# Expert rows transposed by DMA instead of by TensorE in a cross-attention and mixture-of-experts kernel

### What does this kernel compute?

```python
# x: (1, 4096, 512), ctx: (1, 3202, 512), 16 experts, top 2, capacity 512, hidden 256
def attention(ctx, q):                    # one head of width 512
    kp, vp, qp = ctx @ Wk.T, ctx @ Wv.T + bv, q @ Wq.T + bq
    probs = softmax(qp @ kp.T / sqrt(512))
    return (probs @ vp) @ Wo.T + bo

def ffn(x):
    gate_probs = softmax(x @ w_router)
    top_k_probs, ei = top_k(gate_probs, 2)
    # each expert takes its first 512 rows; all first choices come before the second ones
    expert_inputs = dispatch(x, ei, cap=512)                  # (16, 512, 512)
    h = silu(einsum('enc,ech->enh', expert_inputs, w_gate)) * einsum('enc,ech->enh', expert_inputs, w_fc)
    o = einsum('enh,ehc->enc', h, w_proj)
    return sum_over_k(top_k_probs * o[ei, pos])

x = x + attention(ctx, layernorm(x))
x = x + ffn(layernorm(x))
```

### What was edited?

The PE transposes of the experts' rows, their PSUM tiles `tp` and the copies on ScalarE and VectorE are gone, with the float16 identity. In their place SyncE issues transposing transfers from `rows` to `xTe`: four for expert 0, one for each tile, as soon as its gather has landed, and one of 128 x 4096 float16 (32 blocks of 128 x 128) for each later expert, on the queue of the other loads, behind the load of the weights `raw_g` and `raw_f` of the expert after the next. The next gather into a `rows` buffer waits for the transposing transfer out of it. The freed PSUM gives `po` four tiles instead of two, so the four output tiles of `down` need not wait for the copy of the tile two before; `down` runs in one piece.

```diff
--- before.py
+++ after.py
@@ -84,7 +84,6 @@
             return ctx.enter_context(nc.sbuf_tensor(name, shape, dt))
 
         ident = sb("ident", [P, P], F32)
-        ident16 = sb("ident16", [P, P], F16)
         nhalf = sb("nhalf", [P, 1], F32)
         eps_c = sb("eps_c", [P, 1], F32)
         bo_row = sb("bo_row", [P, D], F32)
@@ -1121,7 +1120,7 @@
     sb, sem = v["sb"], v["sem"]
     w_fc, w_gate, w_proj, out_t = (v[n] for n in ("w_fc", "w_gate", "w_proj", "out_t"))
     x1_dram, rows_dram, eo_dram = (v[n] for n in ("x1_dram", "rows_dram", "eo_dram"))
-    tbl_dram, TW, T, ident, ident16 = v["tbl_dram"], v["TW"], v["T"], v["ident"], v["ident16"]
+    tbl_dram, TW, T, ident = v["tbl_dram"], v["TW"], v["T"], v["ident"]
     D, KT, NT, E, CAP, H = (v[n] for n in ("D", "KT", "NT", "E", "CAP", "H"))
     R12, PP, M12, SE, OH2, tot1 = (v[n] for n in ("R12", "PP", "M12", "SE", "OH2", "tot1"))
     J = CAP // P
@@ -1164,8 +1163,7 @@
         assert PER * 2 * D == P * TW
         tbl = got[0:E * J, 0:2].rearrange("m h a d -> m h (a d)")
         pg = [c_.enter_context(nc.psum_tensor(f"pg{i}", [P, 512], F32)) for i in range(4)]
-        po = [c_.enter_context(nc.psum_tensor(f"po{i}", [P, 512], F32)) for i in range(2)]
-        tp = [c_.enter_context(nc.psum_tensor(f"tp{i}", [P, 2 * KT * P], F16)) for i in range(2)]
+        po = [c_.enter_context(nc.psum_tensor(f"po{i}", [P, 512], F32)) for i in range(4)]
 
         e_const = sem("e_const")
         tbl_in = sem("tbl_in")
@@ -1181,9 +1179,8 @@
         wg_in, wf_in, wp_in = sem("wg_in"), sem("wf_in"), sem("wp_in")
         wgh, wgl = sem("wgh"), sem("wgl")
         wph, wpl = sem("wph"), sem("wpl")
-        id_rdy = sem("id_rdy")
-        tp_pe = sem("tp_pe")
-        xt_act, xt_dve = sem("xt_act"), sem("xt_dve")
+        x0_in = sem("x0_in")
+        x_in = [sem(f"x_in{i}") for i in range(2)]
         u_pe = sem("u_pe")
         th_rdy = sem("th_rdy")
         h_rdy = sem("h_rdy")
@@ -1217,6 +1214,10 @@
                     sp.dma_start(x1s[:, bass.ds(first, XT), :],
                                  x1_dram[bass.ds(first, XT)].rearrange("n p d -> p n d")).then_inc(x1_in, 16)
 
+                def transpose_rows(b):
+
+                    sp.dma_start_transpose(xT[:, b].rearrange("p j h k c -> p (j h k) c"), rows[:, b]).then_inc(x_in[b], 16)
+
                 def step(m, b, before, more_gf, more_p):
                     e = 2 * m + b
                     if more_gf:
@@ -1226,7 +1227,14 @@
                     elif more_p:
 
                         sp.wait_ge(u_pe, 4 * e)
+                    if more_p:
+                        sp.wait_ge(g_in[1 - b], 16 * J * (m + 1))
+
+                    if more_p and isinstance(m, int):
+                        transpose_rows(1 - b)
                     load_x1(XT * e)
+                    if more_p and not isinstance(m, int):
+                        transpose_rows(1 - b)
                     if before:
                         for j in range(J):
                             store(e - 1, j)
@@ -1235,6 +1243,10 @@
                         load_p(e + 1)
 
 
+                for j in range(J):
+                    sp.wait_ge(g0_in[j], 16)
+                    sp.dma_start_transpose(xT[:, 0, j].rearrange("p h k c -> p (h k) c"),
+                                           rows[:, 0, 2 * D * j:2 * D * (j + 1)]).then_inc(x0_in, 16)
                 sp.wait_ge(wgl, 2)
                 load_gf(1)
                 step(0, 0, False, True, True)
@@ -1261,7 +1273,9 @@
 
 
 
-                    wait_for(pool, tp_pe, J * (e - 1))
+                    if e == 1:
+                        pool.wait_ge(x0_in, 16 * J)
+                    wait_for(pool, x_in[e % 2], 16 * ((e - 1) // 2))
                     for j in range(J):
                         pool.indirect_dma_start(rows[:, e % 2, 2 * D * j:2 * D * (j + 1)], None, rows_dram,
                                                 bass.IndirectOffsetOnAxis(ap=gidx[:, e, j:j + 1], axis=0),
@@ -1305,22 +1319,14 @@
                     wait_for(act, h_rdy, 2 * e)
                     act.activation(th[:, h, :], pg[2 * h][:], ACT.Tanh, scale=0.5 / (XN_S * W_S)).then_inc(th_rdy, 1)
 
-                def rows_T(e, j, b):
-                    act.wait_ge(tp_pe, J * e + j + 1)
-                    act.activation(xT[:, b, j].rearrange("p h k c -> p (h k c)"), tp[j % 2][:],
-                                   ACT.Copy).then_inc(xt_act, 1)
-
                 def out_rows(e, j):
                     act.wait_ge(o_pe, J * e + j + 1)
                     wait_for(act, o_out[j], 16 * e)
-                    act.activation(o_sb[:, j, :], po[j % 2][:], ACT.Copy, scale=1.0 / (H_S * W_S)).then_inc(o_ev, 1)
-
-                act.activation(ident16[:], ident[:], ACT.Copy).then_inc(id_rdy, 1)
+                    act.activation(o_sb[:, j, :], po[j][:], ACT.Copy, scale=1.0 / (H_S * W_S)).then_inc(o_ev, 1)
+
                 act.wait_ge(d_rdy, 1)
                 act.activation(tmp2[:, :, 1], tmp2[:, :, 0], ACT.Exp).then_inc(pe2, 1)
                 gf_high(0, 0)
-                rows_T(0, 0, 0)
-                rows_T(0, 2, 0)
 
                 def step(e, b, down, more):
 
@@ -1328,17 +1334,10 @@
                         gf_high(e + 1, 1 - b)
                     gate_tanh(e, 0)
                     gate_tanh(e, 1)
-                    if more:
-                        rows_T(e + 1, 0, 1 - b)
                     p_high(e, b)
                     if down:
-                        out_rows(e - 1, 0)
-                        out_rows(e - 1, 1)
-                    if more:
-                        rows_T(e + 1, 2, 1 - b)
-                    if down:
-                        out_rows(e - 1, 2)
-                        out_rows(e - 1, 3)
+                        for j in range(J):
+                            out_rows(e - 1, j)
 
                 step(0, 0, False, True)
                 step(1, 1, True, True)
@@ -1363,10 +1362,6 @@
                     dve.wait_ge(wph, e + 1)
                     dve.scalar_tensor_tensor(out=wp[:, b, :, 1, :], in0=raw_p[:], scalar=W_S, in1=wp[:, b, :, 0, :],
                                              op0=ALU.mult, op1=ALU.subtract).then_inc(wpl, 1)
-
-                def rows_T(e, j, b):
-                    dve.wait_ge(tp_pe, J * e + j + 1)
-                    dve.tensor_copy(xT[:, b, j].rearrange("p h k c -> p (h k c)"), tp[j % 2][:]).then_inc(xt_dve, 1)
 
                 def hidden(e, h, b):
 
@@ -1416,19 +1411,13 @@
                 dve.tensor_tensor(pw[:, :, 1], tmp2[:, :, 1], pw[:, :, 0], ALU.mult)
                 dve.drain()
                 dve.tensor_copy(cidx[:], crow[:]).then_inc(crow_rdy, 1)
-                rows_T(0, 1, 0)
-                rows_T(0, 3, 0)
 
                 def step(e, b, more):
                     if more:
                         gf_low(e + 1, 1 - b)
                     hidden(e, 0, b)
                     hidden(e, 1, b)
-                    if more:
-                        rows_T(e + 1, 1, 1 - b)
                     p_low(e, b)
-                    if more:
-                        rows_T(e + 1, 3, 1 - b)
 
                 for b in range(2):
                     step(b, b, True)
@@ -1461,8 +1450,9 @@
 
                     e, h, w = 2 * m + b, u // 2, (wg, wf)[u % 2]
                     if u == 0:
-                        pe.wait_ge(xt_act, 2 * (e + 1))
-                        pe.wait_ge(xt_dve, 2 * (e + 1))
+                        if isinstance(m, int) and m == 0 and b == 0:
+                            pe.wait_ge(x0_in, 16 * J)
+                        wait_for(pe, x_in[b], 16 * (m + b))
                         pe.wait_ge(wgl, 2 * (e + 1))
                         wait_for(pe, h_rdy, 2 * e)
                     for k in range(KT):
@@ -1471,42 +1461,23 @@
                                             (xT[:, b, :, 0, k, :], xT[:, b, :, 1, k, :]), k == 0, k == KT - 1)
                     last.then_inc(u_pe, 1)
 
-                def rows_T(e, m, j, b):
-
-                    if isinstance(e, int) and e == 0:
-                        pe.wait_ge(g0_in[j], 16)
-                    elif j == 0:
-                        pe.wait_ge(g_in[b], 16 * J * (m + b))
-                    if j < 2:
-                        wait_for(pe, (xt_act, xt_dve)[j % 2], 2 * e)
-                    else:
-                        pe.wait_ge((xt_act, xt_dve)[j % 2], 2 * e + 1)
-                    for i in range(2 * KT):
-                        last = pe.transpose(tp[j % 2][:, i * P:(i + 1) * P],
-                                            rows[:, b, 2 * D * j + i * P:2 * D * j + (i + 1) * P], ident16[:])
-                    last.then_inc(tp_pe, 1)
-
                 def down(e, j, b):
                     if j == 0:
                         pe.wait_ge(h_rdy, 2 * (e + 1))
                         pe.wait_ge(wpl, e + 1)
-                    wait_for(pe, o_ev, J * e + j - 1)
+                    wait_for(pe, o_ev, J * (e - 1) + j + 1)
                     for k in range(HT):
```

(27 more changed lines are left out.)

### What did one profiled run look like?

The page is one execution under the profiler, slowest core; times in us unless marked ns, Lnnn a source line. Parts: engine busy times, 40 slices in busy tenths (PEclk is TensorE's granted clock), DMA queues, the critical chain, the costliest instruction groups (busy, mean ns, idle before and its releaser), DMA issues. The chain is left out here.

```text
span 1757.3 us, 24269 instructions
## 1 busy us (share of the span) xinstructions
PE 1555.9 (89%) x7961; PEld 727.7 (41%) x7961; DVE 812.3 (46%) x2196; ACT 427.0 (24%) x501; POOL 363.6 (21%) x509
## 2 busy tenths in 40 slices
PE   7999999999999999999999999999993799999600
PEld 3444444444444444444444444444441355454300
DVE  3566434444444444444444444444442555555355
ACT  2334321112112211211121122112110344444200
POOL 2244301111111111111111111111111332322176
PEclk9999999999999999999999999999997799999955
DMA  6699723353344335433532443354352677776387
GB/s 202 166 233 232 168 63 68 77 118 76 68 93 109 68 68 109 93 68 77 117 76 68 92 110 67 68 108 94 68 116 73 210 238 242 241 243 231 133 282 255
DMA packets 412399, 232.16 MB, mean 132 GB/s; under 512 B 311754, under 2 KB 361679, under 8 KB 412242
## 3 DMA queue, kind: packets, MB, share of 16 engines
q1 hardware_dynamic: 398624, 196.68, 43.9%
q0 software_dynamic: 12672, 35.10, 7.0%
q10 hardware_dynamic: 1074, 0.02, 0.0%
HBM read 104.11 MB, written 51.90 MB: 89 GB/s over the span
## 5 line engine op out<-in xcount | busy, mean ns | idle before, releaser
L44 PE MATMUL sc<-kT,qt 128*128 128x512 f16 (+1 forms) x896 | 315.4, 357 | 4.7 <-DMA qt<-q_dram 3.0
L45 PE MATMUL sc<-kT,qt 128*128 128x512 f16 (+1 forms) x896 | 315.2, 357 | 0.0
L46 PE MATMUL sc<-kT,qt 128*128 128x512 f16 (+1 forms) x896 | 313.4, 357 | 0.0
L46 PE MATMUL acc<-vv,pT 128*128 128x512 f16 x775 | 293.6, 379 | 0.0
L45 PE MATMUL acc<-vv,pT 128*128 128x512 f16 x775 | 293.6, 379 | 0.0
L44 PE MATMUL acc<-vv,pT 128*128 128x512 f16 x775 | 293.5, 379 | 0.0
L892 DVE TENSOR_SCALAR_CACHE_REDUCE s_sb<-sc 128x512 f32<-128x512 f32 (+1 forms) x224 | 141.1, 632 | 255.7 <-PE sc L46 255.7
L858 ACT ACTIVATE row<-xs 128x512 f16<-128x512 f32 x32 | 20.2, 632 | 628.2 <-DVE xs L939 628.2
L817 POOL TENSOR_TENSOR idf<-ia,ic 128x2 f32<-128x2 f32 x32 | 6.2, 195 | 757.6 <-DVE ia L992 757.6
L848 ACT ACTIVATE p_sb<-s_sb,negb 128x3202 f32<-128x3202 f32 x32 | 95.0, 2969 | 254.2 <-DVE negb L900 254.2
L913 DVE TENSOR_TENSOR p_hl<-p_sb,p_hl 128x3200 f16<-128x3200 f32 x32 | 111.8, 3493 | 56.5 <-ACT p_hl L852 56.5
(11 more groups left out here) (196 smaller groups left out, 2144.5 us busy)
## 6 DMA issues: line engine op xcount, KB each, us to landing
eo_dram<-o_sb SPq DMA_DIRECT2D x64, 256.0 KB, 2.0
x_raw<-in_x_dram SPq DMA_DIRECT2D x32, 256.0 KB, 3.0
q_dram<-q_st SPq DMA_DIRECT2D x32, 256.0 KB, 2.6
qt<-q_dram SPq DMA_DIRECT2D x32, 256.0 KB, 2.8
x_in<-in_x_dram SPq DMA_DIRECT2D x32, 256.0 KB, 3.0
x_dram<-x SPq DMA_DIRECT2D x32, 256.0 KB, 2.2
rows_dram<-row SPq DMA_DIRECT2D x32, 256.0 KB, 2.4
raw_g<-in_L_ffn_w_gate_dram SPq DMA_DIRECT2D x16, 512.0 KB
```

Source lines behind the costliest of these rows:

```text
L44: pe.matmul(out, s_hi, m_hi, start=first, stop=False)
L45: pe.matmul(out, s_hi, m_lo, start=False, stop=False)
L46: return pe.matmul(out, s_lo, m_hi, start=False, stop=last)
```

### What were the times without the change?

| what | value |
|---|---|
| median of 3 runs | 1758.32 us |
| profiled execution | 1759.01 us, its span 1757.3 us |
| TensorE (PE) busy | 1555.9 us, 89% |
| DVE, ACT, POOL busy | 812.3, 427.0, 363.6 us |
| granted clock, mean of the span | 0.954 |
| DMA | 232.16 MB, mean 132 GB/s |
| the expert stage | its first up projection starts at 1374.2 us, its last transposes on PE at 1632.3 us |

### Faster or slower?

The edit cost 0.9% of the run time.

The changed kernel takes 1774.34 us, the median of 4 runs (1771.71 to 1780.2), against 1758.12 us (1756.26 to 1759.01); the ratio is 1.009, 95% interval 1.0063 to 1.0116. It is slower, by 16 us. Three further executions of it took 1766.99, 1773.3 and 1774.96 us, all longer than any of the kernel before.

What follows compares the result with a forecast made beforehand. The prediction took the DMA engines to become the limit in place of TensorE: some 11 experts at +2.0 us, two at -0.8 and the head at -3 give +17, with queue gaps +20: 1778 us, range 1745 to 1802.

Steps and rivals of the forecast that it cites:

- TensorE's saving: Expert stage: two groups of 16 transposes, 0.89 us each, leave TensorE, 17.3 to 15.5 us an expert, 27 us over some 15.
- The limit moves to the DMA side and eats the gain: Expert stage: the added 1.05 MB transposing transfer raises DMA demand from 12.8 to 18.4 to 18.9 us an expert, above TensorE's 15.5.
- The period of 19.3 us: Later experts: DMA demand of 18.4 to 18.9 us at the highest share seen, 0.96, makes some 19.3 us an expert.
- Eleven experts at +2.0, two at -0.8: Later experts: some 11 lose 2.0 us each; the last two, with no weights to load, gain 0.8 us each.
- The head: Start of the expert stage: four small transposes, 3.5 us each, replace PE's; the stall before the second expert shortens by about 3 us.
- a transposed MB at one rate, 5.4 us: Transposing transfers: about 5.4 us of all DMA engines per MB, worked out from the attention stage; the setup stage gives 5.8.

### Why the time was as predicted, and which of its steps were not

The forecast was 1778 us and slower, +20 us; measured were 1774.34 us, +16 us. That the total is so near is luck: two errors of opposite sign offset each other.

**TensorE's saving: right.** The prediction took two groups of 16 transposes, 0.89 us each, off every expert, which leaves 15.5 us. With the transposing transfer shrunk to an eighth an expert took 15.8 us on average, and 15.5 in most.

**The limit moves to the DMA side and eats the gain: right in its outcome, not in its reason.** The prediction added 5.6 to 6.1 us of all DMA engines for the transposed 1.05 MB to the 12.8 us an expert had, 18.4 to 18.9 us. The 14 experts after show a share of 1.04 over 252.4 us, 18.8 us each, but that sum holds packets stretched by a collision. With all bytes kept and the transfer held back until the next gather had landed, the share was 0.89 of 19.9 us, 17.7 us each: the price was some 1 us too high. TensorE (PE), which never waited there before, waits 23.7 us and, at a clock that fell behind the longer waits, is busy for 228.8 us where 219.6 us served for the same matmuls with the small transfer.

**The period of 19.3 us: too long.** The prediction took 0.96, the highest share seen in the setup stage, for the most that the DMA engines can give. The records reached 1.04, and an expert took 18.0 us. Eleven experts at +2.0, two at -0.8 and some 3 us for gaps in the queue made +23 us for the later experts; measured were +8.2.

**The head, from the first up projection to the second: wrong in sign.** The prediction let the stall before the second expert shorten by 3 us, because only the four small transposes were thought of there. The second expert's transfer can't start before its rows are gathered, and nothing hides it: issued at 1380.0 us, landed at 1398.0, PE idle for 14.12 us. From the first to the second up projection it took 26.5 us instead of 16.6, +9.9 us, more than all later experts lost together. With a plain copy of the same bytes it took 17.9. Part of it is where the changed kernel waits. The second expert's gather now waits for the first expert's transposes, although it fills the other buffer; it is issued at 1372.2 us and not, as before, right behind the first. That puts the third expert's gather, in flight from 1380.7 to 1396.3 us, on top of the transfer. With that wait one gather later both gathers would be through at about 1380 us, and the transfer could land in about 7 us instead of 18 (an estimate from these times and the 7.2 us of transfers kept apart). This wasn't tried.

**Why the transfer is dear: a cause that the prediction did not see.** It priced a transposed MB at one rate, 5.4 us. The rate depends on what flies beside it. DMA of the kernel after, in 1386 to 1392 us and in 1483 to 1487 us (the two queues: packets, MB, share):

```profile
DMA packets 1124, 0.61 MB, mean 102 GB/s; under 512 B 1039, under 2 KB 1039, under 8 KB 1124
...
q1 hardware_dynamic: 1023, 0.26, 62.5%
q0 software_dynamic: 101, 0.35, 58.6%
...
DMA packets 3411, 0.89 MB, mean 224 GB/s; under 512 B 3399, under 2 KB 3399, under 8 KB 3411
...
q1 hardware_dynamic: 3411, 0.89, 105.3%
```

In the first stretch the transposing transfer shares the engines with a gather of GpSimd's queue q0: the engines' records are full (121% in sum), and 0.26 MB of it pass in 6 us. In the second it is alone with 0.89 MB in 4 us. The main cause of the measured slow-down is this: a transposing transfer of 1.05 MB for each expert that collides with the gathers, is not hidden in TensorE's 15.5 us, and isn't hidden at all before the second expert. The runs show it from these sides. With a plain copy of the same bytes in its place, all waits kept, the kernel took 1752.7 us, some 5 less than the kernel before: that the transfer transposes is what makes the change a loss. With the transfer shrunk to an eighth it took 1743.2 us. With the gathers taken away from the fourth expert on, it took 1746.7 us and 14 experts 222.1 us instead of 252.4. With the transfer held back until the next gather had landed, it landed in 7.2 us instead of 12.8, though the ring of waits this makes cost the kernel 24 us (1798.1 us). Cutting the transfer in four (1777.1 us) or two (1781.3 us) did not help.

Bytes have a share in it: an expert took 18.0 us with the transposing transfer, 16.8 with the plain copy and 15.8 with the small one, so of the 2.2 us between, 1.0 comes with the bytes and 1.2 with their being transposed. With 1.38 MB of plain loads an expert taken away, and the transfer issued ahead of them, the kernel took 1785.5 us, no less; but there the transfer had a gather beside it in 109 us of the records instead of 32, so this run does not show that plain bytes are free.

Both queues end on the same engines: in the 6 us above SyncE's queue q1 took 62.5% and q0 58.6% of the time of the same 16. This agrees with the Trainium skill, "DMA: Bandwidth & Descriptors", section "Issuing engines are not separate DMA queues": transfers of the scalar, sync and gpsimd engines run on the same 16 DMA engines and interleave. The same page, section "Latency and other measured facts", gives a DMA transpose 261 GB/s with a non-contiguous middle dimension; the transfers that were alone here, at 210 to 289 GB/s, lie on both sides of it. The 102 GB/s beside a gather are far below it.

Not settled: what inside the DMA engines makes a transposing transfer and a gather slow each other; how much of what the run without gathers won back is the collision and how much the gathers' own bytes; and how the loss would change with another order of the two queues that makes no ring, which wasn't tried.

### What carries over to other kernels?

A transpose moved from a busy TensorE to DMA pays only if the transfer hides; price it by its landing time beside the traffic that will fly with it, a gather above all, not by its rate in another stage. Look separately at the first use, where the whole chain gather, transpose, matmul stands open. A wait that keeps two transfers apart can close a ring of waits that costs more than the collision. When a run takes work away, look at what the rest then runs into.

### What did the hardware show that was not expected?

- Beside a gather of another queue the transposing transfer fell from 1033 packets of 256 B a us, with nothing beside it, to 298, and all queues together from 265 to 148 GB/s; beside plain loads they kept 257. The share of busy DMA engines was above 1 in all three: it doesn't tell useful from stretched time.
- SyncE was held for 11.1 us (median) while it issued one transfer of 32 blocks, for 5.8 us without the collision and for 0.7 us by a plain copy of the same bytes; its later stores and loads waited behind it.
